# Feed-forward second half: low halves made in place on the transposed rows, rows handed over in two parts, two sets of banks

### What is the reference?

```python
A, g = _quant_act(x2, ri_in, SELECT)           # fp8 blocks of 16, last 128 columns twice
h = jax.nn.silu(A @ Wg.T * g) * (A @ Wu.T * g) # (1024, 1376)
Am, gm = _quant_act(h, ri_mid, SELECT)
y = Am @ Wd.T * gm                             # (1024, 512)
# _quant_act: x/g; s = max(|block|)/448; q = fp8(v/s)*s; outliers: q1 = qdq(o), q2 = qdq(o - q1)
```

### What does the change do?

TensorE transposes the row once, in transpose mode, into one of two sets of three banks (tile parity), and the matmul with minus the identity accumulates onto these same slots, after ScalarE has read the high halves from them. The plain fp32 matmuls with the identity are gone. The row is handed over twice: `hq_ready` is signalled after the full pass (`quantise`'s third), when TensorE may transpose banks 0 and 1 (8 of 11 slots), and again when the last 128 columns are final. The products of a tile's last three slots are issued in the next tile's turn, between its transposes and its matmuls with minus the identity; for the last tile but one they are issued before the last tile's transposes. `hq` may be overwritten when the transposes are done. The two small scale passes of `quantise` are done for all tiles at once on GpSimd.

```diff
@@ -1790,7 +1790,7 @@
         gm = sb("f_gm", [P, 4])
         hs = sb("f_hs", [P, 3, NT, NBH])
         hy = A16[:, :, :, :].rearrange("p a k n -> p (a k n)").bitcast(F32)[:, 0:2 * FF].rearrange("p (o n) -> p o n", o=2)
-        hso = sb("f_hso", [P, 2, SPLIT // QB16])
+        hso = sb("f_hso", [P, NT, SPLIT // QB16])
         htop = sb("f_htop", [P, NT])
         minus = sb("f_minus", [P, P], F16)
         o_amax = sb("f_o_amax", [P, 3, SPLIT // QB16])
@@ -1803,7 +1803,8 @@
         GA = [ps(f"f_GA{i}", [P, DM]) for i in range(2)]
         UA = [ps(f"f_UA{i}", [P, DM]) for i in range(2)]
         YB = GA
-        LB = [UA[i][:, :].rearrange("p (i n) -> p i n", i=4) for i in range(2)] + [ps("f_LB", [P, 4, P])]
+        TT = (TB, [UA[i][:, :].rearrange("p (i n) -> p i n", i=4) for i in range(2)] + [ps("f_LB", [P, 4, P])])
+        EARLY = 2
 
         names = ("own "
                  "aq_ready at_full a_hi a_lo gu_full th_ready gu_free hmax_ready hall_ready hq_ready ht_full ht_hi "
@@ -1832,6 +1833,10 @@
             nc.gpsimd.memset(m_shift[:, :], -M_FLOOR).then_inc(s["constants"], 1)
             pool.wait_ge(s["hmax_ready"], 1)
             nc.gpsimd.partition_all_reduce(hall[:, :], h1[:, :], P, RMAX).then_inc(s["hall_ready"], 1)
+            pool.wait_ge(s["e_ready"], 1)
+            nc.gpsimd.tensor_scalar(hso[:, :, :], hs[:, 0, :, OH:], hfloor[:, :], None, ALU.max).then_inc(s["constants"], 1)
+            nc.gpsimd.tensor_scalar(hs[:, 2], hs[:, 0], hfloor[:, :], gm[:, 1:2], ALU.max, ALU.mult)\
+                .then_inc(s["constants"], 1)
 
         @block.scalar
         def _(act):
@@ -1868,16 +1873,17 @@
             for t in range(NT):
                 if t + 1 < NT:
                     magnitude(t + 1)
-                for c in range(3):
-                    act.wait_ge(s["ht_full"], t * 3 + c + 1)
-                    for n, w, lo in transposed_parts(c):
-                        ins = copy(hT[0:n, 0, lo:lo + w, :], TB[c][0:n, lo - 4 * c:lo - 4 * c + w, :])
-                    ins.then_inc(s["ht_hi"], 1)
-                for c in range(3):
-                    act.wait_ge(s["lo_full"], t * 3 + c + 1)
-                    for n, w, lo in transposed_parts(c):
-                        ins = copy(hT[0:n, 1, lo:lo + w, :], LB[c][0:n, lo - 4 * c:lo - 4 * c + w, :])
-                    ins.then_inc(s["ht_lo"], 1)
+                for banks in (range(EARLY), range(EARLY, 3)):
+                    for c in banks:
+                        act.wait_ge(s["ht_full"], t * 3 + c + 1)
+                        for n, w, lo in transposed_parts(c):
+                            ins = copy(hT[0:n, 0, lo:lo + w, :], TT[t % 2][c][0:n, lo - 4 * c:lo - 4 * c + w, :])
+                        ins.then_inc(s["ht_hi"], 1)
+                    for c in banks:
+                        act.wait_ge(s["lo_full"], t * 3 + c + 1)
+                        for n, w, lo in transposed_parts(c):
+                            ins = copy(hT[0:n, 1, lo:lo + w, :], TT[t % 2][c][0:n, lo - 4 * c:lo - 4 * c + w, :])
+                        ins.then_inc(s["ht_lo"], 1)
 
         @block.vector
         def _(dve):
@@ -2004,19 +2010,20 @@
             def quantise(t):
 
                 h, m = hy[:, t % 2, :], mm[:, t % 2, :]
-                own.mark(nc.vector.tensor_scalar(hs[:, 2, t, :], hs[:, 0, t, :], hfloor[:, :], gm[:, 1:2],
-                                                 ALU.max, ALU.mult))
-                own.mark(nc.vector.tensor_scalar(hso[:, t % 2, :], hs[:, 0, t, OH:], hfloor[:, :], None, ALU.max))
                 dve.wait_ge(s["m_ready"], 2 * t + 2)
                 own.link(nc.vector.scalar_tensor_tensor(h, m, M_FLOOR, h, ALU.add, ALU.add))
                 own.link(nc.vector.scalar_tensor_tensor(h, h, M_FLOOR, m, ALU.subtract, ALU.subtract))
                 if t >= 1:
-                    dve.wait_ge(s["lo_full"], t * 3)
-                own.mark(nc.vector.tensor_tensor(blocks(hq[:, :]), blocks(h), spread(hs[:, 2, t, :], P, NBH), ALU.mult))
+                    dve.wait_ge(s["ht_full"], t * 3)
+                else:
+                    dve.wait_ge(s["constants"], 4)
+                nc.vector.tensor_tensor(blocks(hq[:, :]), blocks(h), spread(hs[:, 2, t, :], P, NBH), ALU.mult)\
+                    .then_inc(s["hq_ready"], 1)
                 own.link(nc.vector.tensor_tensor(blocks(res[:, :]), blocks(h[:, FF - SPLIT:]),
-                                                 spread(hso[:, t % 2, :], P, SPLIT // QB16), ALU.mult))
+                                                 spread(hso[:, t, :], P, SPLIT // QB16), ALU.mult))
                 own.link(nc.vector.tensor_tensor(res[:, :], H[:, t, FF - SPLIT:], res[:, :], ALU.subtract))
                 second(res[:, :], hfloor[:, :])
+                dve.wait_ge(s["hq_ready"], 2 * t + 1)
                 nc.vector.scalar_tensor_tensor(hq[:, FF - SPLIT:], res[:, :], gm[:, 1:2], hq[:, FF - SPLIT:],
                                                ALU.mult, ALU.add).then_inc(s["hq_ready"], 1)
 
@@ -2061,51 +2068,64 @@
                 gate_up(t, False)
             gate_up(NT - 1, True)
 
-            def transpose_hidden(t):
-                pe.wait_ge(s["hq_ready"], t + 1)
-                for c in range(3):
+            def transpose_hidden(t, banks):
+                if t >= 2:
+                    pe.wait_ge(s["ht_lo"], (t - 2) * 3 + banks[-1] + 1)
+                for c in banks:
                     for i in range(4 * c, min(4 * c + 4, FT)):
                         n = rows_of(i)
-                        ins = nc.tensor.transpose(TB[c][0:n, i - 4 * c, :], hq[:, i * P:i * P + n], ident)
+                        ins = nc.tensor.matmul(TT[t % 2][c][0:n, i - 4 * c, :], hq[:, i * P:i * P + n], ident, start=(i % 4 == 0),
+                                               stop=True, is_transpose=True, skip_group_check=True)
                     ins.then_inc(s["ht_full"], 1)
 
-            def low_halves(t):
-                if t >= 1:
-                    pe.wait_ge(s["ht_lo"], t * 3)
-                for c in range(3):
+            def less_high(t, banks):
+                for c in banks:
+                    pe.wait_ge(s["ht_hi"], t * 3 + c + 1)
                     for i in range(4 * c, min(4 * c + 4, FT)):
                         n = rows_of(i)
-                        nc.tensor.matmul(LB[c][0:n, i - 4 * c, :], hq[:, i * P:i * P + n], ident,
-                                         start=(i % 4 == 0), stop=False)
-                for c in range(3):
-                    pe.wait_ge(s["ht_hi"], t * 3 + c + 1)
-                    for i in reversed(range(4 * c, min(4 * c + 4, FT))):
-                        n = rows_of(i)
-                        ins = nc.tensor.matmul(LB[c][0:n, i - 4 * c, :], minus[0:n, 0:n], hT[0:n, 0, i, :],
-                                               start=False, stop=(i % 4 == 0))
+                        ins = nc.tensor.matmul(TT[t % 2][c][0:n, i - 4 * c, :], minus[0:n, 0:n], hT[0:n, 0, i, :],
+                                               start=False, stop=True, skip_group_check=True)
                     ins.then_inc(s["lo_full"], 1)
 
-            def down_product(t, first):
-                if t >= 2:
-                    pe.wait_ge(s["y_read"], t - 1)
-                for i in range(FT):
+            def product_high(t, tiles):
+                for i in tiles:
                     n = rows_of(i)
                     for b in range(2):
                         nc.tensor.matmul(YB[t % 2][:, :], hT[0:n, 0, i, :], wd16[0:n, b, i, :],
                                          start=(i == 0 and b == 0), stop=False)
-                for i in range(FT):
+
+            def product_low(t, tiles):
+                for i in tiles:
                     n = rows_of(i)
                     if i % 4 == 0:
                         pe.wait_ge(s["ht_lo"], t * 3 + i // 4 + 1)
                     ins = nc.tensor.matmul(YB[t % 2][:, :], hT[0:n, 1, i, :], wd16[0:n, 0, i, :],
                                            start=False, stop=(i == FT - 1))
-                ins.then_inc(s["y_full"], 1)
+                return ins
+
+            FIRST, REST = range(4 * EARLY), range(4 * EARLY, FT)
+
+            def product_rest(t):
+                product_high(t, REST)
+                product_low(t, REST).then_inc(s["y_full"], 1)
 
             pe.wait_ge(s["constants"], 2)
             for t in range(NT):
-                transpose_hidden(t)
-                low_halves(t)
-                down_product(t, t == 0)
+                if t == NT - 1:
+                    product_rest(t - 1)
+                pe.wait_ge(s["hq_ready"], 2 * t + 1)
+                transpose_hidden(t, range(EARLY))
+                if 1 <= t < NT - 1:
+                    product_rest(t - 1)
+                less_high(t, range(EARLY))
+                if t >= 2:
+                    pe.wait_ge(s["y_read"], t - 1)
+                product_high(t, FIRST)
+                pe.wait_ge(s["hq_ready"], 2 * t + 2)
```

(4 more changed lines are left out.)

### Where does the old version spend its time?

The page is one execution under the profiler, slowest core; times in us unless marked ns, Lnnn a source line. Parts: engine busy times, 40 slices in busy tenths (PEclk is TensorE's granted clock), DMA queues, the critical chain, the costliest instruction groups (busy, mean ns, idle before and its releaser), DMA issues. The chain is left out here.

```text
span 1614.1 us, 34178 instructions
## 1 busy us (share of the span) xinstructions
PE 1456.0 (90%) x14191; PEld 926.9 (57%) x14191; DVE 1303.9 (81%) x1893; ACT 831.7 (52%) x1363; POOL 317.1 (20%) x281
## 2 busy tenths in 40 slices
PE   6777999999999999999999996957988887989599
PEld 4555566666666666566566563423544456656465
DVE  5698987987987987987987986278889867777795
ACT  3565555555555655655655642067676646221352
POOL 2020220220220220220230222035333331211000
PEclk9999999999999999999999998979999998999799
DMA  7011211220220220220210200020111105000000
GB/s 213 16 37 49 94 58 28 95 59 27 94 65 21 94 67 19 91 66 17 94 56 16 80 23 19 16 78 17 39 44 36 47 1 175 1 0 0 7 21 26
DMA packets 82352, 80.99 MB, mean 50 GB/s; under 512 B 15728, under 2 KB 63600, under 8 KB 82224
## 3 DMA queue, kind: packets, MB, share of 16 engines
q1 hardware_dynamic: 72768, 54.29, 11.0%
q0 software_dynamic: 9312, 24.66, 5.0%
q10 hardware_dynamic: 144, 0.16, 0.1%
HBM read 66.45 MB, written 12.65 MB: 49 GB/s over the span
## 5 line engine op out<-in xcount | busy, mean ns | idle before, releaser
L751 PE MATMUL OB<-o,aT 128*128 128x512 f16 x1536 | 339.8, 382 | 11.8 <-DVE o L513 11.8
L751 PEld LDWEIGHTS OB<-o,aT 128*128 128x128 f16 x1536 | 150.3, 98 | 197.0 <-issue 12.6
L751 PE MATMUL PJ<-w,XT 128*128 128x128 f16 x3072 | 185.1, 221 | 6.2 <-ACT lk_swap L382 6.2
L751 PEld LDWEIGHTS PJ<-w,XT 128*128 128x128 f16 x3072 | 179.8, 99 | 15.5 <-ACT lk_swap L382 8.7
L751 PE MATMUL PJ<-XT,w 128*128 128x512 f16 x768 | 172.8, 382 | 0.5 <-DVE lv L513 0.5
L382 ACT ACTIVATE lv<-PJ 128x512 f16<-128x512 f32 x64 | 38.2, 597 | 198.4 <-PE PJ L751 198.4
L371 POOL DMA_DIRECT2D scratch<-unit x22 | 12.7, 583 | 562.9 <-DVE unit L644 562.9
L751 PEld LDWEIGHTS PJ<-XT,w 128*128 128x128 f16 x768 | 73.9, 98 | 85.9 <-issue 3.1
L1154 POOL TENSOR_TENSOR x_qs<-x_qs,x_qsum 128x1024 f32<-128x1024 f32 x32 | 60.9, 1903 | 148.0 <-DVE x_qsum L1229 148.0
L686 DVE TENSOR_REDUCE k_raw<-s_sb 128x16 f32<-128x1024 f32 x32 | 39.0, 1220 | 51.3 <-ACT s_sb L475 51.3
L382 ACT ACTIVATE q_swap<-PJ 64x512 f32<-64x512 f32 x128 | 75.8, 592 | 1.5
(11 more groups left out here) (282 smaller groups left out, 3184.8 us busy)
## 6 DMA issues: line engine op xcount, KB each, us to landing
w_raw<-w_q SPq DMA_DIRECT2D x32, 256.0 KB, 2.7
w_raw<-w_lv SPq DMA_DIRECT2D x32, 256.0 KB, 3.6
o_raw<-w_o SPq DMA_DIRECT2D x8, 1024.0 KB, 5.7
o_raw<-w_lo SPq DMA_DIRECT2D x8, 1024.0 KB, 9.0
scratch<-unit POOLq DMA_DIRECT2D x20, 256.0 KB, 2.8
p_down<-scratch_d SPq DMA_DIRECT2D x4, 688.0 KB, 7.3
X<-x SPq DMA_DIRECT2D x8, 256.0 KB, 6.2
kv_raw<-w_k SPq DMA_DIRECT2D x8, 256.0 KB, 4.1
```

The lines of the kernel that those rows point to most:

```text
L751: last = nc.tensor.matmul(out, lhs(a), rhs(b), start=(n == 0), stop=(n == 3 * len(pairs) - 1))
```

### What were the times without the change?

| | us |
|---|---|
| median of three runs (lowest, highest) | 1615.13 (1607.98, 1616.1) |
| the profiled execution's own time | 1616.03 |
| its span in the profile | 1614.1 |
| TensorE busy in the span | 1456.0 (90%) |
| VectorE busy in the span | 1303.9 (81%) |
| ScalarE busy in the span | 831.7 (52%) |
| mean granted TensorE clock, share of full | 0.965 |
| global maximum ready, eight tiles of the second half begin | 1502.2 |
| last matmul of the second half ends | 1610.46 |

### What did the forecast say?

VectorE was to bound the tiles at about 10.7 us, replacing TensorE's 11.40; 5 us from the steady cycle and the rest from first- and last-tile overlap gave about 15 us of gain, hence 1600 us, range 1594 to 1606.

### What happened to the run time?

Faster: a run takes 0.69% less time than it did.

The changed kernel takes 1601.77 us (median of seven runs, 1600.75 to 1604.83); the kernel before, run beside it, 1613.69 us (seven runs, 1607.98 to 1616.1). The ratio is 0.9931, with a 95% interval of 0.9915 to 0.9947: about 12 us, or 0.7%, faster.

What follows compares the result with a forecast made beforehand.

Steps and rivals of the forecast that it cites:

- The mechanism: Second half of the feed-forward: TensorE falls from 11.40 to about 8.95 us a tile, less than VectorE, so the bound moves.
- the sum: First row's full pass ends at 1512.95, the last tile's at 1585.4, TensorE at about 1595.1; before, it ended at 1610.46.
- this cause: Plain fp32 matmuls with the identity removed from TensorE: 1.79 + 0.66 = 2.45 us a tile, all on the chain.
- The bound moved to VectorE: VectorE's tile cycle: 11.40 less 0.34 of idle less about 0.4 for the scale passes, about 10.7 us.
- GpSimd stays off the path: The two small scale passes, about 0.4 us of VectorE's tile, go to GpSimd, which was to delay nothing.
- the last tile, 9.7 us forecast: After the last full pass (1585.4): TensorE's 8.95 us plus about 0.8 waiting for ScalarE's copies, ending at about 1595.1.
- the tiles' pace: Steady cycle of the second half's tiles: 7 x 0.7 = 5 us of the gain of about 15.
- the overlap of the first and last tile with VectorE: At both ends of the second half: the rest of the gain of about 15 us beyond the steady cycle's 5.
- The way to the other side: TensorE's clock halves from idling some 1.7 us: 17.9 us a tile, about 1650 us; chance of slower 0.03.

### Why the gain came, and why it was smaller than forecast

The measured 1601.77 us lie within the predicted 1594 to 1606 and 1.8 us above the 1600 that was named. The mechanism was right: TensorE loses work and VectorE sets the pace. Two terms of the sum were wrong, and together they are larger than the miss in the total.

**The main cause is that TensorE no longer transposes each row a second time.** In the kernel before, TensorE was busy all of the 11.40 us of a tile, 2.45 of them in plain fp32 matmuls with the identity. With these alone removed, in the old order and the old banks, the kernel took 1604.63 us against 1613.25 (ratio 0.9936, 0.9911 to 0.9961); with the whole change but these matmuls put back it took 1613.45 us (1.0005, 0.9991 to 1.0018). The whole change gave 0.9931. In the stretch of the trace from the start of the reduction that gives the global maximum to the start of the last x_add (VectorE's pass that adds the product to x) it is 108.52 us before, 98.70 with the removal alone, 98.26 with the whole change and 110.04 with the matmuls put back. The prediction named this cause, and it stands.

**The bound moved to VectorE, as forecast, at 10.54 us a tile instead of about 10.7.** VectorE repeats after 10.54 us with no wait in the middle tiles, where the kernel before took 11.40. TensorE was to need 8.95 us of a tile and is busy 9.51. The chain that ended last pointed to a loop of TensorE and ScalarE of 10.40 us instead. Moving ScalarE's magnitudes out of that loop changed the chain but not the 10.54 us, and the stretch fell by only 1.15 us, 0.46 of which were a shorter delay of GpSimd. So the loop was a near tie and not the bound of the middle tiles. It was not quite off the path, as the prediction had ScalarE: it held the last tile's full pass for 0.72 us, and moving the magnitudes took that wait away. It also went when the first tile started earlier, with its scales back on VectorE.

**The step that failed first: "GpSimd stays off the path".** The two small scale passes, whose results VectorE's full pass (the one that writes the row for TensorE) multiplies by, were given to GpSimd for all tiles, and it started them 7.20 us after its last instruction, ran 1.82 and 2.66 us, and held VectorE's first full pass for 3.10 us. The sum had this pass end 10.99 us after the start of the maximum's reduction; it ended after 14.06. With the first tile's scales alone put back on VectorE, in time in which it waits for ScalarE anyway, the stretch fell from 98.26 to 94.95 us. No later tile waits for GpSimd. The Trainium skill, "GPSIMD Engine Reference", section "2.1 Instruction dispatch", says that the first call of a freshly loaded routine pays about 6 us (5.95 as measured there from the change of configuration, less the wait for the event) with no instruction in the profile. The trace has such a change of configuration at 1502.0 to 1502.1, just behind the all-reduce, the awaited event at about 1504.6, and the first scale pass at 1509.27: 7.2 us in all, 4.6 beyond the event. That fits the kind of delay but not the exact figure; no run here separates loading from anything else.

**The step that failed second: the last tile, 9.7 us forecast from the end of its full pass to the end, 11.8 measured** (1587.82 to 1599.65). The sum assumed that TensorE would be free when this row came. But the new order postpones the products of a tile's last three slots to the next tile's turn, and for the last tile alone these postponed products stand ahead of the transposes, six and three matmuls, 1.30 + 0.65 us on the chain. The transposes began at about 1589.6, 1.8 us after the row. The remaining 0.3 us is in the copies and matmuls that follow. That another order would save the 1.8 us is not shown, since those products have to be made at some point.

**The two misses make up the difference in the stretch.** Forecast stretch 93.2 us, measured 98.26, 5.1 more: 3.07 in the first tile, 2.1 in the last, and -0.1 in the seven cycles between, in which VectorE's quicker pace (5 x 0.16 = 0.8 us less) and a wait of 0.72 us for the transposes of bank 2 nearly cancel. The gain of the stretch was 10.3 us where 15.3 were forecast. That the total came within 1.8 us of the forecast is partly luck: the kernel before took 1613.69 us over seven runs and not the 1615.13 of three runs from which the forecast was counted, and the gain in the median, 11.9 us, is 1.7 larger than that of the stretch, less than the scatter of single runs.

**Where the gain lies.** The forecast called 5 us the tiles' pace and ten the overlap of the first and last tile with VectorE. Cut where VectorE's last full pass starts, the kernel before has 90.06 + 18.46 us, and by the forecast, which had this pass start at 1585.4 - 1.59 = 1583.8, the gain was to be 8.2 and 7.1 us. The kernel after has 84.84 + 13.42, a gain of 5.2 and 5.0; with the first tile's scales on VectorE it is 81.53 + 13.42, a gain of 8.5 and 5.0. The removal alone has 83.53 + 15.17, a gain of 6.5 and 3.3. So most of the gain at the end, too, comes from a TensorE that does less and is no longer behind, and needs no early handing over. What the rest of the change adds is seen between this kernel and the one with the first tile's scales on VectorE: 2.0 us up to the last full pass, in which VectorE, without the scale passes, repeats after 10.54 us instead of 10.91, and 1.75 us in the last tile, where the early banks and the new order are the likely cause (not separated). GpSimd's late start took 3.3 of these 3.75 back.

**The way to the other side, a fallen clock, did not happen here, but one run came upon it.** The prediction feared that TensorE's new idle time would take it from 2.4 to 1.2 GHz. In the kernel after each of TensorE's waits was under 1 us in the middle tiles and the granted clock there 1.00. With the row handed over only once TensorE waited 3.36 us for it, its matmuls came back at 1.2 GHz, the clock of that tile's stretch was 0.88, and x_add waited 3.58 us for postponed products: 14.2 us a tile and 1625.21 us, 0.7% slower than the kernel before. The Trainium skill, "TensorE: Matmul & The Clock Gate", section "HAM oscillation — how this bites in real kernels", describes waits (there for transfers) that send TensorE back to the low clock each time. The trace agrees in kind: 3.36 us of idle time and then 0.42 to 0.43 us a matmul (in the tile before, 2.85 us and then the same), where 1.16 us of idle time, in the kernel with the removal alone, left the clock at 1.00.

**What stays open.** What the handing over in two parts is worth by itself was not separated, since the postponed products depend on it; nor was it tried whether the last tile's transposes should come ahead of the postponed products, nor why GpSimd starts late. How much of the 14.2 us a tile is the low clock and how much the order of the products is open too.

### What carries over to other kernels?

When work is taken off the engine that bounds, the gain ends at the next engine's cycle: work that out pass by pass, and then follow the first and the last tile by themselves, in the issue order of the code, for what stands ahead of them. Small passes moved to an idle engine are free only if its start is: in the first tile here 0.4 us of VectorE's work became 3.1 us of waiting. A chain of waits that names one loop is no proof of it when another engine repeats within 2% of the same time; move one link and see whether the cycle changes.

### What did the runs show of the hardware?

GpSimd began the first of the scale passes 6.68 to 7.36 us after the all-reduce in all five traces that have them. The pass over 128x64 took 1.82 us in the kernel after and 0.71 in the one with the magnitudes moved, and the one over 128x688 2.66 and 3.83 us: together 4.5 us in both. With one tile's scales fewer they took 1.73 and 3.71 us. So the first passes after an all-reduce did not scale with their size here. While GpSimd ran the longer of them, a 128x128 pass of VectorE with two inputs took 0.74 us instead of 0.29.

An fp32 transpose can be accumulated upon by a later matmul in the same bank, at no cost that the traces show: eight matmuls with minus the identity took 0.61 us onto transposed slots (with the row handed over once) and 0.61 us in banks of their own (before).
